# Score subtractions all on POOL with scores one step ahead, and a second expert layer with its tile weights copied ahead and held in PE

## The diff under test

All subtractions of the maximum go to POOL, which spreads the queries two steps ahead; PE makes scores one step ahead, there are four buffers of probabilities where there were two, and the order on PE within a step is another. In the second expert layer DVE copies the 512 columns of the tile's expert into one of four buffers; PE holds these as weights in four matmuls, with the transposed input of 128 columns moving. The hidden result then comes out transposed, and the two transposes and their copy out of PSUM are gone. The first product lags two steps behind the input transpose, and DVE now reads the expert words as well.

```diff
--- before.py
+++ after.py
@@ -96,10 +96,11 @@
         G = [gath[:, k * TT * P:(k + 1) * TT * P].rearrange("p (t c) -> p t c", c=P) for k in range(2)]
         GB_ = [gath[:, k * 4 * DG:(k + 1) * 4 * DG].rearrange("p (e n) -> p e n", n=DG) for k in range(3)]
-        SB_, PE_, PN_ = ([gath[:, (2 * k + h) * W:(2 * k + h + 1) * W] for h in range(2)] for k in range(3))
+        SB_, PE_ = ([gath[:, (2 * k + h) * W:(2 * k + h + 1) * W] for h in range(2)] for k in range(2))
+        PN_ = [gath[:, (4 + k) * W:(5 + k) * W] for k in range(4)]
         att2 = sb("att2_or_moe", [P, 14 * P])
-        PTB = gath[:, 6 * W:10 * W]
+        PTB = gath[:, 8 * W:12 * W]
         PTS = [PTB[:, 2 * h * W:2 * (h + 1) * W].rearrange("p (n w m) -> p n w m", w=2, m=P) for h in range(2)]
         OS = [att2[:, (2 + h) * W:(3 + h) * W].rearrange("p (a h w q) -> p a h w q", a=2, h=2, q=Q) for h in range(2)]
         TOEP = sb("toeplitz", [P, KA * KX, P])
@@ -147,7 +148,9 @@
             o += n * width
             return views
-        XTS, SG, HD_, HTS = carve(2, P), carve(2, 256), carve(2, 256), carve(2, 256)
+        XTS, SG, HID = carve(2, P), carve(2, 256), carve(4, 256)
+        W12S = [CM[0][:, k * 512:(k + 1) * 512].rearrange("p (a c) -> p a c", c=P) for k in range(RING)]
+        XTS += [CM[0][:, RING * 512 + k * P:RING * 512 + (k + 1) * P] for k in range(2)]
         o = 0
         CMT = [a.rearrange("p (g n) -> p g n", n=P) for a in carve(NB, NG * P)]
@@ -476,28 +479,30 @@
             def shift(n):
+                hf = n % 2
                 pool.wait_ge(S("maxed"), n + 1)
-                sb_ = SB_[1].rearrange("p (w k) -> p w k", k=KEYS)
-                nc.gpsimd.tensor_tensor(sb_, sb_, MXS[:, 1, :].unsqueeze(2).broadcast_to([P, HW_, KEYS]), ALU.subtract).then_inc(S("shifted1"), 1)
+                sb_ = SB_[hf].rearrange("p (w k) -> p w k", k=KEYS)
+                nc.gpsimd.tensor_tensor(sb_, sb_, MXS[:, hf, :].unsqueeze(2).broadcast_to([P, HW_, KEYS]), ALU.subtract).then_inc(S("shifted"), 1)
             def norm(n):
                 hf = n % 2
                 pool.wait_ge(S("rsum"), n + 1)
-                if n >= 2:
-                    pool.wait_ge(S("p_transposed"), n - 1)
-                pn = PN_[hf].rearrange("p (w k) -> p w k", k=KEYS)
+                if n >= 4:
+                    pool.wait_ge(S("p_transposed"), n - 3)
+                pn = PN_[n % 4].rearrange("p (w k) -> p w k", k=KEYS)
                 pe_ = PE_[hf].rearrange("p (w k) -> p w k", k=KEYS)
                 nc.gpsimd.tensor_tensor(pn, pe_, RRC[:, hf, :].unsqueeze(2).broadcast_to([P, HW_, KEYS]), ALU.mult).then_inc(S("probs"), 1)
             def att(hf, at):
                 if at(0) and at(0)[0] == 0:
                     queries(*at(0))
-                if at(-1):
                     queries(*at(-1))
                 if at(2):
                     norm(at(2)[0])
-                if hf and at(0):
+                if at(0):
                     shift(at(0)[0])
+                if at(-2):
+                    queries(*at(-2))
             def add_normed(ph, b):
@@ -575,7 +580,7 @@
                     pe.wait_ge(S("pt_out"), n - 1)
                 for p in range(HW_ // 2):
-                    ins = nc.tensor.transpose(banks[4 + hf][:, p * P:(p + 1) * P], PN_[hf][:, p * P:(p + 1) * P], IDN)
+                    ins = nc.tensor.transpose(banks[4 + hf][:, p * P:(p + 1) * P], PN_[n % 4][:, p * P:(p + 1) * P], IDN)
                 ins.then_inc(S("p_transposed"), 1)
             def weigh(n):
@@ -604,14 +609,16 @@
                 ins.then_inc(S("projected"), 1)
             def att(hf, at):
+                if at(0) and at(0)[0] == 0:
+                    scores(*at(0))
+                if hf and at(6):
+                    project(*at(6))
                 if at(3):
                     transposes(at(3)[0])
-                if at(0):
-                    scores(*at(0))
+                if at(-1):
+                    scores(*at(-1))
                 if at(4):
                     weigh(at(4)[0])
-                if hf and at(6):
-                    project(*at(6))
             def attended(b):
                 for g in range(NG):
@@ -698,30 +705,29 @@
                         pe.wait_ge(S(f"xs_in{h}"), (j - RING * h) * (16 // (2 * RING)) + 16 * (1 + b * through_buffer(h)))
+                    if not isinstance(j, int) or b or j >= 2:
+                        pe.wait_ge(S("xt_out"), j - 1 + b * J)
                     nc.tensor.transpose(banks[r % 2][:, 0:P], XS[h * RING + r], IDN).then_inc(S("x_transposed"), 1)
-                def hid(j, r, e):
+                def hid(j, r):
                     pe.wait_ge(S("xt_out"), j + 1 + b * J)
-
-                    nc.tensor.matmul(banks[2 + r % 2][:, 0:512], XTS[r % 2][:, :],
-                                     W12[:, ds(e, 1), :], start=True, stop=True).then_inc(S("h_full1"), 1)
-
-                def th(j, r):
-                    pe.wait_ge(S("hid1"), j + 1 + b * J)
-
-                    for a in range(2):
-                        ins = nc.tensor.transpose(banks[4 + r % 2][:, a * P:(a + 1) * P], HD_[r % 2][:, a * P:(a + 1) * P], IDN)
-                    ins.then_inc(S("ht_full1"), 1)
+                    pe.wait_ge(S("w12_copied"), j + 1 + b * J)
+                    if not isinstance(j, int) or b or j >= 2:
+                        pe.wait_ge(S("hid1"), j - 1 + b * J)
+
+                    for a in range(4):
+                        ins = nc.tensor.matmul(banks[2 + r % 2][:, a * P:(a + 1) * P], W12S[r][:, a, :], XTS[r][:, :], start=True, stop=True)
+                    ins.then_inc(S("h_full1"), 1)
                 def ym(j, r, e):
                     if isinstance(j, int) and j == 0 and b == 0:
                         pe.wait_ge(S("routed1"), 1)
-                    pe.wait_ge(S("ht_out1"), j + 1 + b * J)
-                    if isinstance(j, int) and (b or j >= 2):
+                    pe.wait_ge(S("hid1"), j + 1 + b * J)
+                    if not isinstance(j, int) or b or j >= 2:
                         pe.wait_ge(S("y_ready"), j - 1 + b * J)
                     for a in range(2):
-                        ins = nc.tensor.matmul(banks[6 + r % 2][:, 0:P], HTS[r % 2][:, a * P:(a + 1) * P], W3[:, ds(e, 1), a, :],
+                        ins = nc.tensor.matmul(banks[6 + r % 2][:, 0:P], HID[r][:, a * P:(a + 1) * P], W3[:, ds(e, 1), a, :],
                                                start=(a == 0), stop=(a == 1))
                     ins.then_inc(S("y_full1"), 1)
@@ -729,10 +735,8 @@
                     ok = lambda k: not isinstance(j, int) or 0 <= j - k < J
                     if ok(0):
                         tx(j, r, h)
-                    if ok(3):
-                        th(j - 3, (r + 1) % RING)
-                    if ok(1):
-                        hid(j - 1, (r + 3) % RING, expert(1))
+                    if ok(2):
+                        hid(j - 2, (r + 2) % RING)
                     if r == 0:
                         load()
                     if ok(4):
@@ -834,7 +838,7 @@
             def expo(n):
                 hf = n % 2
-                act.wait_ge(S(f"shifted{hf}"), n // 2 + 1)
+                act.wait_ge(S("shifted"), n + 1)
                 if n >= 2:
                     act.wait_ge(S("probs"), n - 1)
                 nc.scalar.activation(PE_[hf], SB_[hf], ACT.Exp).then_inc(S("exps"), 1)
@@ -895,7 +899,9 @@
                 def xt(j, r):
                     act.wait_ge(S("x_transposed"), j + 1 + b * J)
-                    nc.scalar.activation(XTS[r % 2][:, :], banks[r % 2][:, 0:P], ACT.Copy).then_inc(S("xt_out"), 1)
+                    if not isinstance(j, int) or b or j >= RING:
+                        act.wait_ge(S("h_full1"), j + 1 - RING + b * J)
+                    nc.scalar.activation(XTS[r][:, :], banks[r % 2][:, 0:P], ACT.Copy).then_inc(S("xt_out"), 1)
                 def nonlin(j, r):
                     act.wait_ge(S("h_full1"), j + 1 + b * J)
@@ -912,8 +918,8 @@
                     ok = lambda k: not isinstance(j, int) or 0 <= j - k < J
                     if ok(0):
                         xt(j, r)
-                    if ok(1):
-                        nonlin(j - 1, (r + 3) % RING)
+                    if ok(2):
+                        nonlin(j - 2, (r + 2) % RING)
                     if ok(4):
                         tail(j - 4, r, 1 - h)
@@ -1037,10 +1043,6 @@
                 tt(three(SB_[hf]), three(banks[2 + hf][:, 0:W]), BIAS[:, :].unsqueeze(1).broadcast_to([P, HW_, KEYS]), ALU.add).then_inc(S("biased"), 1)
                 dve.wait_ge(S("biased"), n + 1)
                 nc.vector.tensor_reduce(MXS[:, hf, :], three(SB_[hf]), AX, ALU.max).then_inc(S("maxed"), 1)
-                if hf == 0:
-                    dve.wait_ge(S("maxed"), n + 1)
-                    tt(three(SB_[hf]), three(SB_[hf]), MXS[:, hf, :].unsqueeze(2).broadcast_to([P, HW_, KEYS]), ALU.subtract).then_inc(S("shifted0"), 1)
-
             def sums(n):
```

(35 more changed lines are left out.)

## The computation

```python
# windowed attention: 8 heads of 16, windows of 8 x 8 keys at a stride of 4
attn = einsum('bhnqd,bhnkd->bhnqk', q, k) + bias[None, :, None]
attn = softmax(attn, axis=-1)          # exp(s - max) / sum
out = einsum('bhnqk,bhnkd->bhnqd', attn, v)
...
# second expert layer, x + ffn(layernorm(x)): 16 experts, hidden 256, top 2
probs = softmax(x @ gate_w + gate_b)
top_probs, top_idx = top_k(probs, 2)
top_probs = top_probs / sum(top_probs)
hidden = silu(x @ w1[e]) * (x @ w2[e])
expert_out = hidden @ w3[e]
y = sum over e of dispatch[e] * expert_out[e]
```

## Baseline

| | before |
|---|---|
| median of 3 runs | 793.76 us (792.57 to 794.21) |
| profiled execution: time, span | 793.25 us, 791.5 us |
| busy over the span: PE, DVE, ACT, POOL | 589.3, 387.1, 311.2, 368.2 us |
| busy in 100 to 120 us (attention): PE, DVE, ACT, POOL | 16.78, 16.61, 14.76, 14.90 us; granted clock 1.00 |
| busy in 620 to 640 us (expert layer): PE, DVE, ACT, POOL | 20.00, 9.28, 10.20, 0.00 us; granted clock 1.00 |
| DVE's score subtraction (L1042) | 24 times, 1,059 ns each |
| POOL's score subtraction (L481), 100 to 200 us | 830 ns each |
| first product of a tile (L706), whole span | 208 records, 602 ns each |
| PE's third product (L724) and its weight loads | 275 ns and 191 ns each |

### One profiled run, no edit

How to read it: one execution, slowest core, us unless ns; L and a number is a source line. 1 busy time by engine, 2 the same in 40 slices (tenths; PEclk the granted TensorE clock), 3 DMA queues, 4 the chain that set the end, 5 groups by cost and what they waited for, 6 DMA issues and landing times.

```text
span 791.5 us, 14631 instructions
## 1 busy us (share of the span) xinstructions
PE 589.3 (74%) x4936; PEld 433.9 (55%) x4937; DVE 387.1 (49%) x1132; ACT 311.2 (39%) x746; POOL 368.2 (47%) x401
## 2 busy tenths in 40 slices
PE   0459888875677999999779599444799999999100
PEld 0247666664455777777557268234477767777000
DVE  5757888876280050110440364774744444444621
ACT  0736777773412353344311312221355545555000
POOL 5446777770227466676340000277574017700574
PEclk9978999997568899999879589655799999999555
DMA  8323222225042233436800000011244234532422
GB/s 320 103 60 95 80 74 75 75 76 213 0 167 79 80 128 132 148 125 201 260 1 0 1 0 1 14 54 50 83 136 119 82 88 113 133 89 72 129 70 63
DMA packets 81256, 74.95 MB, mean 95 GB/s; under 512 B 9069, under 2 KB 74821, under 8 KB 80685
## 3 DMA queue, kind: packets, MB, share of 16 engines
q1 hardware_dynamic: 76588, 64.72, 25.8%
q0 software_dynamic: 4608, 9.45, 4.2%
HBM read 50.92 MB, written 23.63 MB: 94 GB/s over the span
## 4 chain that ended last, share of the span: by engine, by line
PE 58%; DVE 18%; issue 8%; POOL 7%; DMA 3%; ACT 3%; SPq 2%; POOLq 0%; DVEq 0%; ACTq 0%
PE bank L706 11%; PE bank L673 8%; PE bank L657 8%; PE bank L782 8%; PE bank L724 6%; POOL gathered_or_att L541 4%; PE bank L635 3%; PE bank L713 3%; PE bank L223 3%; PE bank L567 3%; POOL gathered_or_att L490 2%; DVE ln_stats L985 2%; DVE normed L1004 2%; PE bank L578 2%; DVE gathered_or_att L1037 2%
## 5 line engine op out<-in xcount | busy, mean ns | idle before, releaser
L517 POOL TENSOR_TENSOR padded_or_w<-padded_or_w,gathered_or_att 128x384 f32<-128x384 f32 x96 | 95.7, 1002 | 75.1 <-ACT padded_or_w L892 50.3
L529 POOL DMA_INDIRECT sorted_x<-normed,slot x72 | 69.9, 971 | 121.9 <-DVE slot L1176 100.6
L541 POOL DMA_INDIRECT gathered_or_att<-sorted_y,slot x72 | 68.6, 953 | 108.1 <-DMA sorted_y<-padded_or_w 86.7
L706 PE MATMUL bank<-padded_or_w,att_or_moe 128*128 x208 | 108.0, 602 | 0.0
L673 PEld LDWEIGHTS bank<-moe_or_conv,padded_or_w 128*128 128x128 f32 x576 | 81.2, 199 | 35.4 <-issue 9.3
L892 ACT ACTIVATE padded_or_w<-bank,moe_b 128x384 f32<-128x384 f32 x96 | 55.6, 581 | 91.9 <-PE bank L657 91.9
L724 PEld LDWEIGHTS bank<-w,att_or_moe 128*128 128x128 f32 x416 | 62.1, 191 | 47.7 <-issue 47.7
L673 PE MATMUL bank<-moe_or_conv,padded_or_w 128*128 128x128 f32 x576 | 83.9, 285 | 5.3 <-POOL padded_or_w L517 5.3
L1196 DVE TENSOR_TENSOR att_or_moe<-att_or_moe,bank 128x256 f32<-128x256 f32 x104 | 43.7, 421 | 89.1 <-ACT att_or_moe L904 89.1
L657 PE MATMUL bank<-chan_major,moe_or_conv 128*128 128x384 f32 x192 | 83.5, 522 | 0.9 <-ACT padded_or_w L892 0.9
L904 ACT ACTIVATE att_or_moe<-bank 128x256 f32<-128x256 f32 x104 | 40.0, 385 | 77.1 <-PE bank L706 77.1
(11 more groups left out here) (166 smaller groups left out, 1087.7 us busy)
## 6 DMA issues: line engine op xcount, KB each, us to landing
gathered_or_att<-combine SPq DMA_DIRECT2D x24, 768.0 KB, 4.0
padded_or_w<-windows SPq DMA_DIRECT2D x192, 48.0 KB, 1.9
sorted_x<-zeros SPq DMA_DIRECT2D x26, 256.0 KB, 3.6
padded_or_w<-sorted_x SPq DMA_DIRECT2D x26, 256.0 KB, 3.0
sorted_y<-padded_or_w SPq DMA_DIRECT2D x26, 256.0 KB, 2.4
padded_or_w<-in_moe_w SPq DMA_DIRECT2D x1, 4096.0 KB, 13.0
residual<-in_x_tok SPq DMA_DIRECT2D x2, 1152.0 KB, 6.3
out<-residual SPq DMA_DIRECT2D x12, 192.0 KB, 2.1
```

The source lines that it names most:

```text
L517: nc.gpsimd.tensor_tensor(HB[n % DRING], HB[n % DRING], GB_[k % 3][:, n % 4, :], ALU.mult).then_inc(S("gated"), 1)
L529: nc.gpsimd.indirect_dma_start(xs_dram[b], bass.IndirectOffsetOnAxis(ap=POS[b][:, k, t:t + 1], axis=0), TN[b][:, t, :], None).then_inc(S(f ...
L541: nc.gpsimd.indirect_dma_start(G[k][:, t, :], None, ys_dram[b], bass.IndirectOffsetOnAxis(ap=POS[b][:, k, t:t + 1], axis=0)).then_inc(S(f" ...
L706: nc.tensor.matmul(banks[2 + r % 2][:, 0:512], XTS[r % 2][:, :], W12[:, ds(e, 1), :], start=True, stop=True).then_inc(S("h_full1"), 1)
```

## Expected

The prediction took POOL, perhaps tied with PE, to bound attention after the change and PE to bound the second expert layer. From 793.8 us it subtracted 12 and 22 us, giving about 760 us, range 750 to 775.

## Measured

The edit saved 3.0% of the run time.

The changed kernel takes 768.04 us (median of 8 runs, 766.9 to 771.1) where the kernel before takes 792.41 us (8 runs beside them, 790.23 to 794.21): ratio 0.970, 95% interval 0.9681 to 0.972. That is 24.4 us less, inside the forecast range of 750 to 775 us, with 760 us as the forecast middle. The profiled execution spans 767.9 us, 23.6 us less than the 791.5 us before.

A forecast was written before the change was run, and what follows sets the result against it.

The forecast's parts named there:

- 12 us forecast: Attention: a pair of steps falls from 5.40 us to 4.8 to 4.95 us, which saves 12 us, all on the path.
- PE would stop waiting for POOL's probabilities: Attention: with scores one step ahead and four probability buffers, PE no longer stops behind POOL; a pair took 5.40 us.
- POOL's six operations at 0.79 us: Attention: the added sixth operation makes POOL's work 4.74 us a pair, so POOL becomes the bound or ties with PE.
- DVE's relief from its 1.06 us subtraction: Attention: DVE loses its subtraction, 1.06 us mean, from every second step.
- PE's own 4.7 us of work: Attention: PE's work by its durations is about 4.7 us a pair, so PE may tie with POOL as the bound.
- 24 pairs at 0.5 us: Attention: 24 pairs of steps, each about 0.5 us shorter, with small bubbles left, save 12 us.
- 22 us forecast: Second expert layer: a tile falls from 1.63 us to about 1.42, which over 104 tiles saves 22 us.
- PE is the bound: Second expert layer: PE is gapless and sets the tile's 1.63 us.
- the two hidden transposes (0.22 us) go: Second expert layer: the change removes PE's two transposes of the hidden result, 0.22 us of a tile.
- the copy does not become a bound: Second expert layer: DVE's 512-element copy, 0.35 to 0.7 us, leaves DVE at most about 1.3 us a tile, a near second bound.
- 104 tiles x 0.21 us: Second expert layer: without hidden transposes, four 128-column products at about 0.88 us replacing one at 0.86, saving 22 us.
- The rival: Second expert layer: DVE's tile takes 1.85 us, the layer loses 23 us, about 805 us in all; chance of slower 0.04.

## Review

### Why the kernel became 24.4 us faster, and where the forecast of 760 us was off

**The main cause.** The gain has two parts of about equal size. With the new expert layer alone the kernel took 780.7 us where the kernel before it took 793.6 us: 12.9 us. The new attention takes it to 768.0 us. That second part comes from the new order of work, not from the place of the subtractions: with the new order, its four probability buffers and its earlier queries, but the even subtractions back on DVE, the kernel took 768.6 us. Within that order the scores one step ahead are what it cannot do without: with everything changed but the scores no longer ahead it took 815.4 us. What the buffers and the earlier queries add by themselves was not measured.

**Attention: 12 us forecast, about 12 us measured, for half of the reason given.** The prediction said that PE would stop waiting for POOL's probabilities and that POOL's six operations at 0.79 us, 4.74 us a pair of steps, would be the bound. Both held. Before, PE's transposes, which stand ahead of the next scores, waited for POOL in every pair, as in the timeline before:

```profile
102.11 0.55 PE L578 MATMUL bank<-consts,gathered_or_att 128*128 128x128 f32 x3 [0.74 <-POOL gathered_or_att L490]
```

In the changed kernel no such wait is left between 80 and 150 us. Measured are 4.72 us a pair, down from 5.40, with POOL gapless. With the projection moved behind the rest of PE's step the pair stayed at 4.72 us, so POOL is a bound of its own. Two steps failed, though. First, it counted DVE's relief from its 1.06 us subtraction among the gains. The move is worth 4.6 us in the old order (780.7 to 776.0 us) and nothing measurable in the new one (768.6 against 768.0 us), where the pair is 4.69 us with the split and 4.72 without. Second, it took PE's own 4.7 us of work as what ties with POOL. PE's work is less, 4.3 us a pair (busy 18.37 us of 20 in the changed kernel), so PE has gaps, and the tie is a ring, a chain of waits that comes back to its own start: ACT's row output frees the projection, the projection stands ahead of the transposes on PE, ACT waits for the transposes, and its copies and exponentials stand ahead of its next row output. With the even subtractions on DVE the pair was 4.69 us with POOL not full; halving the value loads left it there, and moving the projection last took it to 4.62 us.

**Given back at the end of attention, and luck in the 12 us.** The prediction counted 24 pairs at 0.5 us and nothing for the end of the stage. The pairs save more, 24 x 0.68 = 16.3 us, and the end gives 2.7 us back: from the last exponential sum to the last row output it was 7.3 us before and is 10.0 us after, so that the trace keeps 13.6 us. The two errors go opposite ways, and the 12 us came out close by luck. Of the 2.7 us, 0.7 are the clock: PE's granted clock was 0.88 over the last 16 us, against 1.00 before, and the last projection took 1.62 us instead of 0.89. In the kernel without weight copies, whose attention is the same, that projection took 0.89 us and the stretch 9.2 us. With half of the value loads it was 9.2 us and with the projection last 9.4 us, so neither explains any of the remaining 1.9 us. Its cause stays open.

**The second expert layer: 22 us forecast, 12.9 us measured.** That PE is the bound, that the two hidden transposes (0.22 us) go, and that the copy does not become a bound held: PE is gapless, and without any copy the tile stayed at 1.45 us. Two things failed. The first is the size of the term 104 tiles x 0.21 us. A tile saves 0.18 us, as the four products take 0.89 us where one of 512 columns took 0.86 and 0.88 was forecast, and the tile is 1.45 us instead of 1.42 (the forecast's own terms add up to 1.43): 18.7 us for 104 tiles. Not every tile saves that: the last four of each image come out while the pipeline drains, in 4.2 us where it was 3.8 before, and two tiles came 0.4 and 0.7 us late. From the first output tile to the last it is 167.5 us before and 152.1 us after, 15.4 us less. The second is that the prediction had no term for the start. The first product needs a weight copy by DVE, and DVE makes it only after all routing and after reading the expert word, while the kernel before had two tiles of products done by then. From the last routing result to the first third product it is 6.6 us instead of 3.0. Without the copies it was 1.65 us, and the kernel took 764.2 us, 3.9 us less than the change (2.7 us less in this layer by the traces).

**The rival did not come.** It was a DVE whose word reading, arithmetic and 512-element copy would take longer than PE's tile, 1.85 us a tile and 805 us in all. The copy takes 0.42 us, three in a row 1.11 us, DVE is busy 10.8 us of 20 in the steady state, and a tile took 1.45 us with the copies and without. The Trainium skill says ("VectorE: DVE Perf Modes", Mode 2×_2P) that a copy between SBUF buffers can use both read ports and so move two fp32 elements a cycle at 0.96 GHz. By that the 512 elements take an estimated 0.27 us and at one a cycle 0.53 us; the measured 0.42 us, overhead included, agrees with the faster mode.

**The sum.** 792.4 - 24.4 = 768.0 us against 760: 9 us too much for the expert layer, attention right in size. The forecast also started from 793.8 us, 1.4 us above the 792.4 of the larger set. The untouched stretch between the two stages took 1.9 us longer in the profiled execution, and in other kernels with the same code there it took from 376.3 to 382.1 us, so that this is scatter.

### What to carry to other kernels

When engines run in a fixed order, look for the ring that passes through two of them, and test an order change and a work move one at a time: here the order gave 12 us and the moved work nothing on top of it, and the same order with one element left out lost 22 us against the kernel before. Once one wait is gone, expect the next bounds close behind (here 4.72, 4.69 and 4.62 us). An operation put ahead of a pipeline on an engine that is still finishing the previous stage is paid for at the start, even when it is free per tile: here 6.6 us instead of 3.0. And where an untouched stretch scatters by some us from one execution to the next, read a small gain in the stage that was edited.

### What the runs showed of the hardware

DVE's subtraction of two SBUF operands and a POOL operation slow each other, and in these rows the one that starts second pays. Before, DVE's subtraction began 0.11 us after a POOL operation and took 1.13 us. With the new order and split subtractions it began 0.03 us before POOL's query expansion: it took 0.56 us, and POOL's operation 1.21 us instead of 0.83. From the timelines of the kernel before, and of that kernel:

```profile
102.02 0.83 POOL L473 TENSOR_TENSOR padded_or_w<-qy,consts 128x384 f32<-128x384 f32 x1
...
102.13 1.13 DVE L1042 TENSOR_TENSOR gathered_or_att<-gathered_or_att,score_max 128x384 f32<-128x384 f32 x1
```
```profile
100.84 0.56 DVE L1048 TENSOR_TENSOR gathered_or_att<-gathered_or_att,score_max 128x384 f32<-128x384 f32 x1
100.87 1.21 POOL L476 TENSOR_TENSOR padded_or_w<-qy,consts 128x384 f32<-128x384 f32 x1
```

The Trainium skill ("GPSIMD Engine Reference", Specifications) says that GpSimd shares its SBUF interfaces with VectorE and contends with DVE instructions that read two SBUF inputs. The traces agree, with 0.4 to 0.6 us lost by whichever came second. The addition of the bias, which reads PSUM and SBUF, took 0.56 us beside POOL and disturbed nothing.

Four products with 128 x 128 held weights and 128 moving columns each took 0.89 us, where one with 512 moving columns took 0.86 us, both at granted clock 1.00. From 551 to 556 us of the changed kernel the granted clock was 0.50, the lower of its two levels (1.2 GHz), and the first tile's four products took 2.05 us instead of 1.06. PE had made only three transposes between a wait of 5.4 us and the one of 5.15 us, and the first of them already took 0.45 us instead of 0.27.
